# Mode-mix evictions over all 128 partitions, with the valid half picked by a two-pass centring matmul

## The diff under test

Each mixing bank is copied by two instructions over all 128 partitions, one for each column block, into two separate halves of `m2`; the rows that are not valid are copied too. `m2` grows from 6 pieces of 384 columns to 6 of 768, the last two of them in a free part of `xg`. The centring constant becomes two 128 x 64 matrices, each with zeros in the rows that are not valid in its half, and every centring matmul becomes two that accumulate in PSUM.

```diff
@@ -103,7 +103,7 @@
     ci = dk
     xg = sb("xg", [P, QUADS * 2048])
     xs = xg[:, 0:72 * 32]
-    m2 = dk[:, 0:6 * 8 * 48]
+    m2 = [dk[:, k * 768:(k + 1) * 768] for k in range(4)] + [xg[:, 2304 + k * 768:3072 + k * 768] for k in range(2)]
     gi = xg
     ss = cw[0:96, 0:NKY * P]
     wm = sb("wm", [P, 3 * PIECE])
@@ -118,7 +118,7 @@
         return cst[:, off - n:off]
 
     ident, fw, fh, fhi, fwi, cbd, cbd2 = (take(128), take(96), take(96), take(256), take(256), take(128),
-                                          take(64))
+                                          take(128))
     convT, fc0T = h[:, 0:512], h[:, 512:544]
     fc1z, fc2w, fc3w = take(512), take(64), take(32)
     cols = take(4)
@@ -433,8 +433,10 @@
             for n in range(N_TS):
                 out, full = ring(n, A_TS, B_TS)
                 for m in range(4):
-                    at = n * 384 + m * 96
-                    last = mm(out[0:96, m * 64:(m + 1) * 64], m2[:, at:at + 96], cbd2, start=True, stop=True)
+                    for half in range(2):
+                        at = half * 384 + m * 96
+                        last = mm(out[0:96, m * 64:(m + 1) * 64], m2[n][:, at:at + 96],
+                                  cbd2[:, half * 64:(half + 1) * 64], start=(half == 0), stop=(half == 1))
                 last.then_inc(full, 1)
                 if n in MODE_SLOTS["ts"]:
                     slot()
@@ -568,15 +570,15 @@
             for n, src in even("f3", N_F3, A_F3):
                 A(f3_dst(xs, n), f3_src(src), ACT.Identity).then_inc(s_aD, 1)
             for n, src in even("mix", N_MIX, A_MIX):
-                for part in range(4):
-                    done = A(mix_dst(m2, n, part), mix_src(src, part), ACT.Identity)
+                for half in range(2):
+                    done = A(mix_dst(m2, n, half), mix_src(src, half), ACT.Identity)
                 if n == 0:
                     dcb = g * LAYERS + st
                     done.then_inc(s_dc, 1)
                     act.wait_ge(s_dcc, 16 * dcb + 16)
                     A(dcs[:, :], dcc[:, 2:3], ACT.Identity, scale=float(PX)).then_inc(s_dc, 1)
                     act.wait_ge(s_dc, 2 * dcb + 2)
-                    done = A(m2[0:32, 0:384].rearrange("p (m z) -> p m z", z=48)[:, :, 0], src[0:32, 0:8],
+                    done = A(m2[0][0:32, 0:384].rearrange("p (m z) -> p m z", z=48)[:, :, 0], src[0:32, 0:8],
                              ACT.Identity, bias=dcs[:, :])
                 done.then_inc(s_aD, 1)
             for n, src in even("ts", N_TS, A_TS):
@@ -712,8 +714,8 @@
             for n, src in odd("f3", N_F3, B_F3):
                 V.tensor_copy(f3_dst(xs, n), f3_src(src)).then_inc(s_bD, 1)
             for n, src in odd("mix", N_MIX, B_MIX):
-                for part in range(4):
-                    last = V.tensor_copy(mix_dst(m2, n, part), mix_src(src, part))
+                for half in range(2):
+                    last = V.tensor_copy(mix_dst(m2, n, half), mix_src(src, half))
                 last.then_inc(s_bD, 1)
             for n, src in odd("ts", N_TS, B_TS):
                 V.tensor_copy(ts_dst(ss, n), ts_src(src)).then_inc(s_bD, 1)
@@ -748,16 +750,14 @@
     return bank[:, 0:384].rearrange("p (m z) -> p m z", m=4)
 
 
-def mix_dst(m2, n, part):
+def mix_dst(m2, n, half):
     pair, k12 = n // 4 * 2 + n % 2, n // 2 % 2
-    return m2[32 * part:32 * part + 32, pair * 384:(pair + 1) * 384].rearrange("p (m k r) -> p k r m", m=8, k=24)[
+    return m2[pair][:, half * 384:(half + 1) * 384].rearrange("p (m k r) -> p k r m", m=8, k=24)[
         :, CHUNK_MODES * k12:CHUNK_MODES * (k12 + 1)]
 
 
-def mix_src(bank, part):
-    half = part % 2
-    return bank[32 * part:32 * part + 32, 0:CHUNK_MODES * 32].rearrange(
-        "p (k v r m) -> p v k r m", k=CHUNK_MODES, v=2, r=2)[:, half]
+def mix_src(bank, half):
+    return bank[:, 0:CHUNK_MODES * 32].rearrange("p (k v r m) -> p v k r m", k=CHUNK_MODES, v=2, r=2)[:, half]
 
 
 def ts_dst(ss, n):
@@ -804,7 +804,8 @@
         fhi[e, :, 1, e, :, 0] = -np.sin(a.T) / H
         fhi[e, :, 1, e, :, 1] = np.cos(a.T) / H
     cbd = np.kron(np.eye(4), np.eye(WIDTH) - 1.0 / WIDTH)
-    cbd2 = np.kron(np.kron(np.eye(2), np.ones((2, 1))), np.eye(WIDTH) - 1.0 / WIDTH)
+    halves = [np.kron(np.eye(2), np.eye(2)[:, [r]]) for r in range(2)]
+    cbd2 = np.kron(np.concatenate(halves, 1), np.eye(WIDTH) - 1.0 / WIDTH)
     pad = lambda m, n: np.concatenate([m, np.zeros((P - m.shape[0], n))], 0) if m.shape[0] < P else m
     fwp = np.zeros((P, 96))
     fwp[:, 0:48] = fw.reshape(P, 48)
```

## What the kernel has to compute

```python
x_ft = jnp.fft.rfft2(x)
out_ft = out_ft.at[:, :, :M1, :M2].set(jnp.einsum('bixy,ioxy->boxy', x_ft[:, :, :M1, :M2], w1))
out_ft = out_ft.at[:, :, -M1:, :M2].set(jnp.einsum('bixy,ioxy->boxy', x_ft[:, :, -M1:, :M2], w2))
x1 = jnp.fft.irfft2(out_ft, s=(h, w))
...
h = layer_norm(x1 + x2, ln_g[i], ln_b[i])     # over the 32 channels
```

## The kernel as it stood

| What | Value |
|---|---|
| Time, median of 3 (lowest to highest) | 6924.59 us (6918.96 to 6933.77) |
| The profiled execution's own time, and its span | 6917.17 us, 6915.3 us |
| Busy: TensorE, VectorE, GpSimd, ScalarE | 71%, 66%, 59%, 58% |
| Mean granted TensorE clock | 0.765 |
| Chain that ended last: PE, DVE, issue, POOL, ACT | 33%, 27%, 14%, 14%, 11% |

### Its profile

One profiled execution on the slowest core, in us unless ns is written; L12 is line 12 of the kernel. 1 busy time (PEld: TensorE's weight loads), 2 busy tenths in 40 slices (PEclk: granted clock), 3 DMA queues, 4 the chain that ended last, 5 costly groups with the idle time before them and its releaser, 6 DMA issues.

```text
span 6915.3 us, 135962 instructions
## 1 busy us (share of the span) xinstructions
PE 4916.3 (71%) x44522; PEld 3840.7 (56%) x44522; DVE 4543.7 (66%) x14790; ACT 3998.5 (58%) x9660; POOL 4080.6 (59%) x4100
## 2 busy tenths in 40 slices
PE   8887778767786877877787778867788677861111
PEld 7864667366663766456663666546664566721111
DVE  5556777577775767576775777667775767764441
ACT  5554566755675656745666556755667456662322
POOL 0002667656674677746675666745776566757775
PEclk9897877867787878867788778867788677885555
DMA  1000222111221122212221222211221112211111
GB/s 40 22 15 28 58 67 64 46 53 56 62 62 42 56 62 61 58 48 57 60 64 41 58 64 60 58 40 55 61 63 55 51 55 60 62 37 51 52 52 42
DMA packets 182081, 362.74 MB, mean 52 GB/s; under 512 B 88000, under 2 KB 90048, under 8 KB 181184
## 3 DMA queue, kind: packets, MB, share of 16 engines
q0 software_dynamic: 131072, 268.70, 14.1%
q1 hardware_dynamic: 50256, 84.79, 3.9%
HBM read 351.10 MB, written 2.10 MB: 51 GB/s over the span
## 4 chain that ended last, share of the span: by engine, by line
PE 33%; DVE 27%; issue 14%; POOL 14%; ACT 11%; DMA 1%; DVEq 1%; ACTq 0%; SPq 0%; POOLq 0%
POOL ffn L1084 14%; PE psum L437 4%; PE psum L312 3%; DVE dk L716 3%; PE psum L425 3%; DVE ffn L1241 3%; PE psum L344 3%; PE psum L296 2%; PE psum L283 2%; ACT ffn L1194 2%; PE psum L447 2%; PE psum L407 2%; PE psum L284 2%; DVE ffn L1344 2%; DVE ffn L1320 2%
## 5 line engine op out<-in xcount | busy, mean ns | idle before, releaser
L1084 POOL DMA_INDIRECT ffn<-in_kv,ffn x4096 | 4080.4, 996 | 2797.9 <-issue 1860.8
L1194 ACT ACTIVATE ffn<-ffn 128x128 f32<-128x128 f32 x4096 | 1300.0, 393 | 823.3 <-DMA ffn<-in_kv,ffn 819.5
L623 DVE TENSOR_REDUCE ssq<-sq 128x16 f32<-128x512 f32 x640 | 437.3, 683 | 467.9 <-ACT yz L497 405.9
L296 PE MATMUL psum<-cst,yz 128*128 128x128 f32 x2560 | 455.5, 306 | 404.0 <-ACT h L504 231.5
L296 PEld LDWEIGHTS psum<-cst,yz 128*128 128x128 f32 x2560 | 322.3, 156 | 694.7 <-issue 404.6
L283 PEld LDWEIGHTS psum<-wconv,h 128*128 128x128 f32 x4096 | 532.2, 201 | 238.4 <-ACT yz L497 165.8
L283 PE MATMUL psum<-wconv,h 128*128 128x128 f32 x4096 | 591.0, 290 | 77.6 <-ACT yz L497 75.0
L494 ACT ACTIVATE sq<-psum 128x512 f32<-128x512 f32 x640 | 379.2, 592 | 420.6 <-PE psum L284 243.0
L312 PE MATMUL psum<-cst,pl 128*128 128x96 f32 x4096 | 578.3, 290 | 1.0 <-DVE pl L662 0.9
L312 PEld LDWEIGHTS psum<-cst,pl 128*128 128x128 f32 x4096 | 549.1, 209 | 5.3 <-issue 3.3
L425 PE MATMUL psum<-xg,wm 32*64 32x32 f32 x18432 | 487.6, 277 | 82.8 <-DVE dk L716 47.4
(11 more groups left out here) (145 smaller groups left out, 8923.0 us busy)
## 6 DMA issues: line engine op xcount, KB each, us to landing
wm<-in_modes SPq DMA_DIRECT2D x192, 384.0 KB
ffn<-in_kv,ffn POOLq DMA_INDIRECT x4096
tower<-pl SPq DMA_DIRECT2D x512, 2.0 KB
h<-in_x SPq DMA_DIRECT2D x64, 48.0 KB
ffn<-in_consts SPq DMA_DIRECT2D x1, 1497.0 KB, 8.8
ffn<-tower SPq DMA_DIRECT2D x32, 32.0 KB
out<-ffn SPq DMA_DIRECT2D x32, 32.0 KB, 2.3
cst<-in_consts SPq DMA_DIRECT2D x1, 818.0 KB, 4.4
```

The source lines that it names most:

```text
L296: last = nc.tensor.transpose(t_bank[:, j * P:(j + 1) * P], z[:, j * P:(j + 1) * P], ident)
L623: V.tensor_reduce(ssq[:, b * 64 + (i % 4) * 16:b * 64 + (i % 4 + 1) * 16], sq[:, (i % 2) * BANK:(i % 2 + 1) * BANK].rearrange("p (a c) -> ...
L1084: self.nc.gpsimd.indirect_dma_start(out=self.gb[:, at:at + 128], out_offset=None, in_=self.d["kv"], in_offset=bass.IndirectOffsetOnAxis(ap ...
L1194: last = A(row, row, ACT.Identity, scale=self.wt[:, n * TOPK + k:n * TOPK + k + 1])
```

## On the chip

New time over old: 1.0098, so slower.

The changed kernel takes 6993.84 us (6987.52 to 6996.11) against 6923.45 us: a ratio of 1.0098, 95% interval 1.0081 to 1.0116, about 70 us slower. The profiled execution of the changed kernel spans 6994.3 us, 79.0 us more than the one before.

What follows compares the result with a forecast made beforehand. VectorE was taken to bound the mixing, TensorE the exposed centring. Plus 254 us for the second pass, minus 130 to 158 us for copies, minus 5 to 25 us for shrinking idle: likeliest 7015 us, range 6900 to 7060 us.

Steps and rivals of the forecast that it cites:

- The second pass costs as much as the first and is exposed: Centring matmul: a second accumulating pass costs 7.93 us per stage like the first, plus 254 us, fully exposed.
- The clock stays at its lower level: Centring matmul: the granted clock stays at 0.50 (1.2 GHz), as in its 7.94 us of busy time before.
- The strongest way to a faster kernel: Longer centring: clock rises inside it, added cost falls to 125 us, kernel about 6890 us; faster by over 0.2%: chance 0.22.
- Something of 5 to 25 us comes back because the idle ahead of the centring shrinks: Before the centring: TensorE's idle shrinks, so 5 to 25 us may come off the net cost.
- VectorE sets the pace of the mixing: Mixing and the wait behind it: they wait for VectorE, busy 22.83 of 24.2 us and 9.0 of 9.7 us.
- The saving of 130 to 158 us: Mixing copies: 12 fewer per stage save 4.5 to 5.5 us in 28 stages, about 1 us in the first group.

## Review

### Why the prediction held, and which of its terms did not

The measured 6993.84 us lies inside the forecast of 6900 to 7060 us and 21 us below its likeliest 7015 us. The change made the kernel slower because the centring matmul, which nothing hides and which runs at 1.2 GHz, was doubled: it grew by 245.2 us over the 32 stages (279.9 to 525.1 us), while the cheaper copies took 176.1 us off the mixing and the wait behind it (994.6 to 818.5 us). These are intervals of TensorE's timeline, added up. Put on the old kernel alone, the second pass cost 257 us; without it, the wide copies alone made the kernel 120 us faster than before.

- **The second pass costs as much as the first and is exposed: held.** Forecast was plus 254 us; the matmuls' busy time grew by 245.8 us (253.7 to 499.5 us) and the interval from their start to the next step by 245.2 us, so the term was 9 us too large.
- **The clock stays at its lower level: held.** The strongest way to a faster kernel was a rise to 2.4 GHz inside the longer centring. In the stage that was read closely the granted clock is 0.50 for all 16.1 us, with TensorE busy for 15.60 us of them, a record takes 368 ns on average in both kernels, and the centring's granted clock averages 0.50 in every one of the 32 stages.
- **Something of 5 to 25 us comes back because the idle ahead of the centring shrinks: not on the whole.** The idle did shrink, from 176.7 to 100.9 us in all, and the two inverse steps behind the centring took 5.3 us less, but the transform ahead of the mixing took 10.1 us more, so 4.8 us went instead. 8.8 us of the 10.1 us lie in four stages in which the granted clock of that transform averaged 0.76 to 0.85 instead of 1.00; what lowered it is not shown. The gain behind the centring is there when the second pass is in both kernels: with wide copies the inverse steps take 380.0 us, with narrow ones 392.7 us. But the second pass alone adds 7.3 us to them (385.3 to 392.7 us), which the forecast did not count.
- **VectorE sets the pace of the mixing: mostly held.** With VectorE's copies put back to four per bank, the changed kernel took 7158.75 us, 165 us more; with ScalarE's put back, 7060.69 us, 67 us more. Without ScalarE's wide copies 52.5 us of the 176.1 us in mixing and wait were lost, so ScalarE was the next limit, to which the forecast gave no price.
- **The saving of 130 to 158 us was mis-sized.** It was reckoned as 12 copies of 478 ns per stage, 5.7 us at most, and 4.5 to 5.5 us in the 28 stages with feed-forward work. Mixing and wait lost 6.1 us on average in those, and by layer 6.0, 7.8, 5.9 and 4.8 us. The duration of one copy was right (479 ns), but it is not what a copy costs the engine: two wide copies, one behind the other, overlap, and four narrow ones do not.

That the forecast came within 21 us is in part luck. The saving was 18 to 46 us larger and the second pass 9 us cheaper than forecast, and against these stand the 5 to 25 us that were to come back, where 4.8 us were lost.

The overlap is to be seen on VectorE's timeline (start, length, work), in the kernel before and in the changed one:

```profile
3103.16 1.95 DVE L716 COPY dk<-psum 32x192 f32<-32x192 f32 x4
```

```profile
3151.00 0.80 DVE L718 COPY dk<-psum 128x192 f32<-128x192 f32 x2
```

Four copies of 478 ns take 1.95 us, so they start 0.49 us apart, (1.95 - 0.48) / 3, and each begins when the one in front has ended. Two of 479 ns take 0.80 us, so the second begins 0.32 us behind the first. A bank costs 1.15 us less instead of 0.96 us, 6.9 us per stage instead of 5.7 us. The neighbours overlap too. A bank's copies between the same two instructions, before and after:

```profile
3118.27 0.23 DVE L1272 CAST ffn<-ffn 128x128 f32<-128x128 uint32 x1
3118.53 1.94 DVE L716 COPY dk<-psum 32x192 f32<-32x192 f32 x4
3120.50 0.29 DVE L1277 SCALAR_TENSOR_TENSOR ffn<-ffn 128x128 f32<-128x128 f32 x1
```

```profile
3164.32 0.23 DVE L1273 CAST ffn<-ffn 128x128 f32<-128x128 uint32 x1
3164.46 0.80 DVE L718 COPY dk<-psum 128x192 f32<-128x192 f32 x2
3165.10 0.28 DVE L1278 SCALAR_TENSOR_TENSOR ffn<-ffn 128x128 f32<-128x128 f32 x1
```

From the end of the first to the start of the last it is 2.00 us before and 0.55 us after, 1.45 us less. Six banks per stage would make 8.7 us at most, which has room for the 7.8 us of the second layer. The Trainium skill, on its page "VectorE: DVE Perf Modes", section "Two Vector instructions with no wait between them", states it as a model: an instruction whose input or output starts in another group of 32 partitions than that of the last one that read or wrote the same memory starts only when every earlier VectorE instruction has finished. By that rule the second, third and fourth narrow copies are held and the second wide one is not, and the trace agrees with 0.49 us against 0.32 us. The kernel before also shows the start partition apart from the width. The first narrow copy of a bank always starts at partition 0. In the lines above it comes after the fourth copy of another bank, which read PSUM from partition 96 on, and it starts 0.03 us after the end of the CAST; so in all 7 such cases. Where an instruction that reads PSUM from partition 0 on (L1353) stood between, the same copy starts 0.08 to 0.09 us before the CAST has ended, again in all 7 cases:

```profile
3288.75 0.23 DVE L1272 CAST ffn<-ffn 128x128 f32<-128x128 uint32 x1
3288.89 1.94 DVE L716 COPY dk<-psum 32x192 f32<-32x192 f32 x4
```

ScalarE's copies show two such spacings as well (1.96 us for four, 0.82 us for two), but width and start partition change together there.

What the prediction did not have at all is the second limit. GpSimd's gathers run beside the four spectral layers, here called the tower, and the two terms of the change therefore don't add: minus 120 us for the copies alone and plus 257 us for the pass alone make plus 137 us, and together they gave 70 us, 67 us less. With wide copies and a single pass the tower becomes short enough to wait more for gathers: its mode parts lost 169.7 us, and 56.4 us of the 67 us came back between them, where ScalarE waited 924.3 us for gathered rows instead of 819.5 us. With a quarter of the gathers left out, the copies alone saved 193.5 us (6647.08 to 6453.55 us), and nothing came back between the mode parts (3963.3 and 3962.2 us); about 15 us of the larger saving came from a higher granted clock in the mixing of seven stages. In the changed kernel the tower is about as long as before, so the gathers take nothing extra (4067.5 and 4068.2 us between mode parts), and the copies are worth 191 us there: 7184.85 us with the second pass alone, 6993.84 us with both. The gathers' share of the engine hides how near they were: they are busy for 59% of the span, but in a row they start 1.25 us apart though one is busy for 996 ns on average, and most of the idle time in front of them has no releaser in the profile, as the kernel before shows:

```profile
L1084 POOL DMA_INDIRECT ffn<-in_kv,ffn x4096 | 4080.4, 996 | 2797.9 <-issue 1860.8
```

### What to carry to other kernels

Before work is moved from one engine to another, find what covers each of them at that place: here a copy cost shared by two engines was traded for TensorE time that stood alone on the path, at the lower clock, and every microsecond of it counted. When copies are made fewer, count the spacing of the instructions from start to start and not only their durations; when a saving brings the main path near another engine's pace, price that engine too, since the next 100 us may then belong to it.

### What the runs showed of the hardware

- A copy of 192 elements per partition takes 478 ns over 32 partitions and 479 ns over 128, but four narrow ones at changing start partitions follow each other at 0.49 us and two wide ones at 0.32 us. A narrow copy at partition 0 started 0.03 us after the end of the instruction in front when the last read of PSUM had been from partition 96 on, and 0.08 to 0.09 us before that end when it had been from partition 0 on. VectorE's mixing copies were busy for 366.9 us before and 154.9 us after, 58% less for half the number.
- The granted clock stayed at 0.50 through 15.60 us of nearly unbroken matmuls of 96 x 64 in the changed kernel; in the stage shown it rose only in the next step, of 256 columns, and over the centring of each of the 32 stages it averaged 0.50. With the second pass put on the old kernel alone it was lower beside the centring too: 0.75 instead of 0.77 in the first inverse step and 0.98 instead of 1.00 in the transform ahead of the mixing, over all stages.
- Leaving out a quarter of the gathers made the kernel before 274 us faster (6921.47 to 6647.08 us), and 104 us of that lay in the tower between the mode parts, where the gathers had not looked like the limit: GpSimd is busy for only 59% of the span. Gathers in a row start 1.25 us apart (median of the 4096), 0.25 us more than the 996 ns for which one is busy on average.
